# Paired scores in the attention's last three periods, and four gated products ahead of the Newton steps in the last stage

### What is the reference?

```python
def attn(x, Wq, bq, Wk, bk, Wv, bv, Wo, bo):          # x: 4 x 2048 x 256, 16 heads of 16
    q, k, v = heads(x @ Wq.T + bq), heads(x @ Wk.T + bk), heads(x @ Wv.T + bv)
    p = softmax(einsum('bhnd,bhmd->bhnm', q, k) * 4.0)
    return merge(einsum('bhnm,bhmd->bhnd', p, v)) @ Wo.T + bo

def ffn(x, W_r, W_k, W_v, mu_r, mu_k):
    x_prev = x shifted by one token (zeros first)
    r = sigmoid((mu_r * x + (1 - mu_r) * x_prev) @ W_r.T)
    k = (mu_k * x + (1 - mu_k) * x_prev) @ W_k.T
    return r * (square(relu(k)) @ W_v.T)

x = x + attn(layernorm(x), ...)
x = x + ffn(layernorm(x), ...)
```

### Which lines change?

In the attention's last three periods the two score pairs of the next step stand next to each other, and the piece of later work comes behind the product with V. In the last stage the gated products of blocks 4, 6, 8 and 10 stand ahead of the Newton steps of the next pair, GpSimd waits for those Newton steps before it adds the residual to these products, and ScalarE takes the second gate and a square ahead of normalisings in these pairs. The rest of `vector` is the same order written differently.

```diff
         for n in range(SPAN * (PERIODS - LEAD), STEPS):
-            last_fills(n, 1, n + 1, 0)
-            early(n - SPAN * (PERIODS - LEAD))
-            last_fills(n + 1, 0, n + 1, 1)
+            last_fills(n, 1, n + 1, 1)
             if n == STEPS - 1:
                 beside_last(te)
             times_v(n)
+            early(n - SPAN * (PERIODS - LEAD))
...
+    GATED_FIRST = range(3, 7)
...
         def finish(blk):
             vy.wait(pool, blk, "gated")
+            if blk // 2 + 1 in GATED_FIRST and blk % 2 == 0:
+                ln.wait(pool, blk // 2 + 1, "offset")
             gy.done(pool.tensor_tensor(y[blk % 2][:, :, :], y[blk % 2][:, :, :], x1[blk % SUMS][:, :, :], ALU.add))
...
             square(blk)
             keep_gate(blk)
-            if more:
+            if blk // 2 + 1 in GATED_FIRST:
+                keep_gate(blk + 1)
+                normalise(blk + 2)
+                square(blk + 1)
+                normalise(blk + 3)
+            elif more:
                 normalise(blk + 2)
                 keep_gate(blk + 1)
                 normalise(blk + 3)
...
-        for blk in range(0, BLOCKS, 2):
-            gated(blk)
...
+        gated(0)
+        for n in range(inputs.SLICES):
+            inputs.invert(dve, B - 1, n)
+        for blk in range(0, LAST - 1, 2):
+            pair, more = blk // 2 + 2, blk + 4 < BLOCKS
+            if more:
                 residual(blk + 4)
+            inputs.shift(dve, blk + 2)
+            gated(blk + 1)
+            if more:
                 residual(blk + 5)
+            inputs.shift(dve, blk + 3)
+            if more:
+                inputs.means(dve, pair)
+            if pair in GATED_FIRST:
+                gated(blk + 2)
+            if more:
+                inputs.newton(dve, pair)
+            if pair not in GATED_FIRST:
+                gated(blk + 2)
+        for half in range(2):
+            last_half(half)
```

More of the change, by code:

```diff
@@ L1823, in vector @@
         vy.start(dve)
-        for blk in range(0, BLOCKS, 2):
-            gated(blk)
[L1826 to L1829, removed]
-                residual(blk + 4)
[L1831 to L1838, removed]
-                residual(blk + 5)
[L1840 to L1844, removed]
+        gated(0)
[4 more added lines that the diff above has]
+            if more:
+                residual(blk + 4)
+            inputs.shift(dve, blk + 2)
+            gated(blk + 1)
+            if more:
+                residual(blk + 5)
+            inputs.shift(dve, blk + 3)
[9 more added lines that the diff above has]
+            last_half(half)
     def key(te, blk):
```

### What did one profiled run look like?

One profiled execution on the slowest core, in us unless ns is written; L12 is line 12 of the kernel. 1 busy time (PEld: TensorE's weight loads), 2 busy tenths in 40 slices (PEclk: granted clock), 3 DMA queues, 4 the chain that ended last, 5 costly groups with the idle time before them and its releaser, 6 DMA issues.

```text
span 2763.9 us, 60092 instructions
## 1 busy us (share of the span) xinstructions
PE 2728.3 (99%) x23674; PEld 912.4 (33%) x23674; DVE 2496.9 (90%) x4853; ACT 2486.8 (90%) x2863; POOL 374.5 (14%) x751
## 2 busy tenths in 40 slices
PE   9999999999999999999999999999999999999999
PEld 6552222222222222222222222222222222224776
DVE  5659999999999999999999999999999999985774
ACT  7779999999999999999999999999999999997555
POOL 6760000000000000000000000000000000103551
PEclk9999999999999999999999999999999999999999
DMA  5641010100000000000010101010101000212531
GB/s 197 216 151 58 11 33 12 31 14 23 19 20 22 22 22 23 22 22 22 16 29 9 32 11 33 12 33 11 34 12 43 25 20 20 59 40 82 167 125 46
DMA packets 135290, 124.36 MB, mean 45 GB/s; under 512 B 49888, under 2 KB 117344, under 8 KB 135008
## 3 DMA queue, kind: packets, MB, share of 16 engines
q1 hardware_dynamic: 135008, 120.52, 14.2%
HBM read 72.75 MB, written 47.19 MB: 43 GB/s over the span
## 4 chain that ended last, share of the span: by engine, by line
PE 83%; DVE 6%; SPq 5%; ACT 3%; issue 1%; DMA 1%; POOL 0%; ACTq 0%; POOLq 0%
PE psum L1378 34%; PE psum L1278 18%; PE psum L1338 16%; PE psum L1408 4%; DVE a_mx L1056 4%; PE psum L1868 2%; ACT a_copied L982 2%; PE psum L1293 2%; PE psum L1423 2%; PE psum L447 2%; SPq L153 2%; PE psum L1856 2%; DMA a_qs<-q_parts 1%; SPq L158 1%; SPq L126 1%
## 5 line engine op out<-in xcount | busy, mean ns | idle before, releaser
L1056 DVE TENSOR_REDUCE a_mx<-psum 128x1 f32<-128x512 f32 x3096 | 1929.5, 683 | 106.0 <-PE psum L1338 94.8
L1278 PE MATMUL psum<-a_qs,a_ks 50*128 50x512 f16 x4096 | 791.4, 383 | 4.6 <-ACT p_x L973 0.5
L973 ACT ACTIVATE m_gate<-psum 128x1024 f32<-128x1024 f32 x684 | 679.9, 1035 | 40.9 <-PE psum L1278 37.0
L973 ACT ACTIVATE p_x<-psum 128x1024 f32<-128x1024 f32 x682 | 678.2, 1035 | 39.5 <-PE psum L1278 36.2
L973 ACT ACTIVATE m_y<-psum 128x1024 f32<-128x1024 f32 x682 | 678.2, 1035 | 38.6 <-PE psum L1278 34.7
L1338 PE MATMUL psum<-a_ks,a_qs 48*128 48x512 f16 x3596 | 691.1, 383 | 17.6 <-DVE a_mx L1056 12.3
L1378 PE MATMUL psum<-m_gate,a_vst 128*32 128x512 f32 (+1 forms) x4576 | 413.5, 433 | 0.0
L1378 PE MATMUL psum<-m_y,a_vst 128*32 128x512 f32 (+1 forms) x4560 | 412.3, 433 | 0.0
L1378 PE MATMUL psum<-p_x,a_vst 128*32 128x256 f32 (+1 forms) x4560 | 412.2, 433 | 0.0
L1278 PEld LDWEIGHTS psum<-a_qs,a_ks 50*128 50x128 f16 x4096 | 197.6, 93 | 584.5 <-ACT p_x L973 139.7
L1051 DVE CUSTOM_DVE_ANT_0 a_copied<-psum,a_copied 128x512 f32<-128x512 f32 x500 | 324.1, 685 | 18.2 <-PE psum L1338 17.0
(11 more groups left out here) (149 smaller groups left out, 1641.4 us busy)
## 6 DMA issues: line engine op xcount, KB each, us to landing
m_x<-x SPq DMA_DIRECT2D x24, 512.0 KB, 5.5
a_qs<-q_parts SPq DMA_DIRECT2D x384, 32.0 KB, 2.1
sums<-a_o SPq DMA_DIRECT2D x256, 34.0 KB
q_parts<-m_split SPq DMA_DIRECT2D x16, 512.0 KB, 3.2
v_rows<-m_v SPq DMA_DIRECT2D x16, 512.0 KB, 2.8
k_parts<-m_split SPq DMA_DIRECT2D x16, 512.0 KB, 3.9
a_ks<-k_parts SPq DMA_DIRECT2D x64, 128.0 KB
a_vin<-v_rows SPq DMA_DIRECT2D x64, 128.0 KB, 5.6
```

Source lines behind the costliest of these rows:

```text
L973: ac.activation(p_sb[n % WEIGHTS][:, 2 * pair:2 * pair + 2, :], psum[:, at:at + 2, :], ACT.Exp, scale=SCALE).then_inc(s_exp, 1)
L1056: dve.tensor_reduce(peak, psum[:, bank(at), :], AX.X, ALU.max).then_inc(s_mx, 1)
L1278: mm = te.matmul(psum[:, pair_of_banks(u) + par, :], ks[row:row + MR, (it // QB) % 2, pair, c * P:(c + 1) * P], qs[row:row + MR, it % QRIN ...
```

### How long did it take before?

| what | value |
|---|---|
| time, median of 3 runs | 2765.91 us (2765.03 to 2765.93) |
| time of the profiled execution | 2765.67 us |
| its span | 2763.9 us |
| TensorE busy | 2728.3 us, 99% |
| VectorE busy | 2496.9 us, 90% |
| ScalarE busy | 2486.8 us, 90% |
| granted TensorE clock, whole run | 1.0 |
| key of the last stage waiting for the gated product | 2.8 us in 5 waits, longest 0.7 us |
| 16 matmuls of a receptance or value in the chain of waits, with no wait | 3.45 us |
| attention's last 24 steps | about 2476 to 2533 us from the start of the span |
| last stage | about 2533 us to the end |

### Faster or slower?

The kernel needs nearly the same time, 0.17% less.

Over 18 runs of each kernel the changed one takes 2761.06 us (2760.56 to 2761.66) and the kernel before 2765.93 us (2764.83 to 2767.73). The ratio is 0.9983, with a 95% interval of 0.9976 to 0.9989: 4.87 us faster, clear of the noise, and just under 0.2% of the time. The profiled execution of the changed kernel took 2761.08 us, its span 2759.3 us; TensorE is 99% busy and its granted clock 1.0, as before.

The account below looks back on a forecast made before the run. TensorE was taken as the limit in both places. From 2765.9 us, 1.9 us off for the attention's score pairs and 3.4 us off for the last stage's moved products gave 2760.6 us, range 2758.0 to 2763.6 us.

Parts of the forecast that it names:

- The attention's term: Attention's last 24 steps: score pairs side by side save 0.10 us per step in eighteen steps, 1.9 us in all.
- 3.4 us for it: Last stage: four gated products moved ahead of the Newton steps end the key projections' waits, 3.4 us less.
- strongest way to the other side: Last stage: transposes wait for later normalising, four pairs grow by 1.22 us each, 2768.9 us; slower by over 0.2%: 0.05.
- the product's 1.22 us: Last stage, VectorE: normalising starts later by the moved product's 1.22 us and by a gate, just early enough for TensorE.
- eighteen of the 24 steps: Attention's last steps: those carrying a piece (k = 1 to 8, 12 to 21) gain 0.10 us each; the others stay.
- The prediction's 0.99 us: Last stage, receptance to key: 4.44 us against 3.45 us of matmuls, 0.99 us lost, shown by three of four moved products.

### Why was the prediction right?

The prediction was 2760.6 us; measured were 2761.06 us, inside the range, and the 0.5 us that it was short lie mainly in one term, the attention's. The forecast stood so close to a gain of 0.2% (0.48 for more than that, 0.47 for less) that the side of that line on which the time fell, just below it, was luck.

The main cause of the outcome is the moved products. Four of the last stage's key projections no longer wait behind VectorE's ten Newton steps (the iteration for the layer norm's inverse root) for their PSUM banks: with this part alone the kernel took 2762.4 us, 3.4 us less than before. The prediction said 3.4 us for it, worked out from the distance between the receptance and the key (4.44 and 3.87 us, with 3.45 us of matmuls between). The trace bears the step out: the two distances are now 3.56 and 3.45 us, and the key's waits for the product fell from 2.8 us in five waits to 0.4 us in one, that of a key whose product was not moved. From the key of block 4 to that of block 13, which holds the four pairs, the profiled execution went from 135.5 to 132.2 us, 3.3 us less; from the first key on it is 3.2 us. The exact 3.4 us of the part alone is in part luck: in its profiled execution 0.57 us came from another key, which waits for a product that was not moved, and the time ahead of the attention's last steps was 0.42 us longer. Even with only the attention changed, the time from the key of block 4 to that of block 13 was 0.65 us shorter than before, so a single trace fixes the term to some tenths of a microsecond only.

The prediction's strongest way to the other side was that the later normalising becomes what the transposes wait for. In the changed kernel it does not, but by little: one block's normalising ends at 2639.11 us and its transposes start at 2639.36 us. That mechanism exists, and the new wait of GpSimd is what keeps it out. With this wait removed, GpSimd's add of 2.35 us held a Newton step for 2.34 us, the transposes grew from 1.04 to 1.82 us, and the stretch from the key of block 5 to that of block 13 went from 118.4 us back to 121.6 us (121.3 us before the change). The Trainium skill, "SBUF — State Buffer", section "SBUF: two separate sides", says that VectorE and GpSimd share a port pair as an exclusive lock: of a VectorE instruction with two SBUF inputs and a GpSimd operation that reads SBUF, the one that starts first holds the pair for its whole length and the other waits. The trace agrees: the add started 0.02 us ahead of that Newton step, which has two SBUF inputs and took 2.34 us in place of 0.17 us. The prediction did not reckon with this: it counted only the product's 1.22 us as a delay of normalising, and its sum holds because the diff brought the wait along.

ScalarE's new order, the third edit of the last stage, adds nothing that could be measured: with the old order put back the kernel took 2760.7 us.

The attention's term was mis-sized: 1.9 us were predicted, and from the last maxima matmul to the first key of the last stage the time shrank by 1.44 us, from 60.07 to 58.63 us (1.29 us by the times of a run with this part alone, whose interval includes no change). The size per step was right (eighteen steps of the stated 0.10 us make 1.8 us, though, not 1.9): a step that carries a piece of the last stage's work went from 2.70 to 2.60 us, and with the second score pair placed apart again, and the piece left behind the product, it went back to 2.70 us. What was wrong is the count, that eighteen of the 24 steps gain and the others, paced by the exponentials, stay. Two of the eighteen gain nothing. One is the step in which a piece comes back after three steps without one. In ScalarE's timeline of the kernel before, and then of the changed kernel (exponentials are L973; in brackets the idle time before and what ended it):

```profile
2505.02 1.03 ACT L973 ACTIVATE p_x<-psum 128x1024 f32<-128x1024 f32 x1
...
2507.68 1.03 ACT L973 ACTIVATE m_gate<-psum 128x1024 f32<-128x1024 f32 x1 [0.35 <-PE psum L1278]
```

```profile
2502.42 1.94 ACT L973 ACTIVATE m_y<-psum 128x1024 f32<-128x1024 f32 x2
2504.25 1.94 ACT L973 ACTIVATE p_x<-psum 128x1024 f32<-128x1024 f32 x2
2507.24 1.94 ACT L973 ACTIVATE m_gate<-psum 128x1024 f32<-128x1024 f32 x2 [1.05 <-PE psum L1278]
```

From 2504.25 to 2507.24 us are 2.99 us; in the kernel before it was 2.66 us (2505.02 to 2507.68 us). There the first score pair of the next step stood ahead of the piece, and ScalarE worked on while the piece ran; now product and piece both stand ahead of it, and ScalarE is idle for 1.05 us: 0.33 us lost. The other is the step with the transposition of the shifts (L1346), 2.95 us against 2.89 us before: the transposition uses a pair of score banks, and the second score pair starts at 2480.18 us, just behind ScalarE's copy out of those banks (2479.87 to 2480.12 us). That this copy is what it waits for is read from the order in time; no run tests it. Worked out: 16 steps of 0.105 us are 1.68 us, less 0.33 and 0.06 us, and some 0.1 us more for the step of k = 0, whose piece the prediction left out: 1.4 us, against the 1.44 us measured.

### What carries over to other kernels?

A short product that frees a buffer for the limiting engine belongs ahead of a chain of small dependent steps on its own engine, if the chain has room; measure the gap from start to start on the limiting engine, since the idle time in a profile (0.72 us) is less than what a stop costs: from the receptance to the key it took 4.44 us with this wait and 3.56 us without, 0.88 us. The prediction's 0.99 us for it was against 3.45 us, and 0.11 us stayed, with the receptance's own short wait. When such a move releases another engine earlier, look at what that engine then runs beside the chain: here the early release alone would have cost 3.1 us. And an order that saves time in the full steps is to be checked at the steps where the pattern changes.

### What did the runs show of the hardware?

An element-wise add on GpSimd of 128 x 1024 values stopped a VectorE instruction on 128 x 8 values for its whole length, 2.34 us in place of 0.17 us, in the run without the wait; the instruction after it took 0.17 us again.

Two score matmuls between matmuls of other shapes took 0.32 us of TensorE's chain, four in a row 0.54 us. With one turn from one kind of matmul to another less in a step (three in place of four), the step fell from 2.70 to 2.60 us: about 0.10 us for a turn between these kinds. A piece of four output-projection instructions took 1.06 us among the attention's matmuls whether it stood behind scores or behind the product with V, while sixteen in a row took 3.46 us, 0.87 us for four.

Where the order of work is the same, kernels still differ by several tenths of a microsecond: from the key of block 1 to that of block 2 it took 15.55 to 16.13 us. It goes with the moment at which the landing of a transfer sets off a GpSimd multiplication. Where that started 24.1 to 24.3 us after the first key (two kernels), the step took 15.55 us and block 2's key had no wait; at 24.7 us (two kernels) it took 15.90 us, with a wait of 0.2 us; at 25.5 to 26.0 us (three kernels, that before and the changed one among them) 16.12 or 16.13 us, with 0.4 us. VectorE's mixing of the shifted tokens, which runs beside it, took 4.85 us for its two halves in these three kernels and 3.8 us in the other four. That this delay is what makes the key wait fits all seven traces, but no run moved the transfer alone.
